# The source counts of the last 22 edge tiles are gathered by GpSimd instead of picked by TensorE and VectorE

**Trace summary.** One profiled execution on the slowest core, in us unless ns is written; L12 is line 12 of the kernel. 1 busy time (PEld: TensorE's weight loads), 2 busy tenths in 40 slices (PEclk: granted clock), 3 DMA queues, 4 the chain that ended last, 5 costly groups with the idle time before them and its releaser, 6 DMA issues.

```text
span 935.0 us, 23988 instructions
## 1 busy us (share of the span) xinstructions
PE 815.8 (87%) x6260; PEld 720.3 (77%) x6260; DVE 749.4 (80%) x4295; ACT 660.4 (71%) x2096; POOL 570.9 (61%) x605
## 2 busy tenths in 40 slices
PE   0799999999999978999998999997888788888880
PEld 0698988999999976888886989986776666666660
DVE  3799999999999987767776777768999777777770
ACT  0366767777777878888886677676777678888871
POOL 3776666666666205777736777737777777774132
PEclk9999999999999999999999999999889999999995
DMA  2534444444453235666655676665554445555431
GB/s 73 162 91 142 119 134 129 137 131 138 126 159 98 64 108 152 188 199 192 187 171 160 196 210 196 192 181 164 149 146 128 144 129 181 182 183 166 146 107 41
DMA packets 119303, 137.94 MB, mean 148 GB/s; under 512 B 21264, under 2 KB 107501, under 8 KB 119172
## 3 DMA queue, kind: packets, MB, share of 16 engines
q1 hardware_dynamic: 100356, 98.57, 33.4%
q0 software_dynamic: 18816, 37.85, 15.7%
HBM read 79.09 MB, written 57.97 MB: 147 GB/s over the span
## 4 chain that ended last, share of the span: by engine, by line
PE 73%; DVE 13%; ACT 5%; issue 3%; DMA 2%; POOL 1%; SPq 1%; ACTq 0%; DVEq 0%; POOLq 0%
PE bank L381 12%; PE bank L383 9%; PE bank L371 7%; PE bank L589 7%; PE bank L579 6%; PE bank L1101 5%; PE bank L501 4%; PE bank L492 4%; ACT dhT L397 3%; PE bank L479 2%; DVE zout L436 2%; PE bank L365 2%; PE bank L493 2%; PE bank L486 2%; PE bank L480 2%
## 5 line engine op out<-in xcount | busy, mean ns | idle before, releaser
L790 POOL DMA_INDIRECT gx<-in_x,idx x196 | 194.4, 992 | 101.5 <-DVE res L543 62.3
L790 POOL DMA_INDIRECT gx<-u_dram,idx x196 | 184.9, 944 | 90.3 <-issue 46.8
L381 PE MATMUL bank<-Ix,drT 128*128 128x129 f32 (+1 forms) x784 | 159.8, 286 | 33.0 <-ACT dhT L397 18.4
L381 PEld LDWEIGHTS bank<-Ix,drT 128*128 128x128 f32 (+1 forms) x784 | 118.3, 191 | 50.6 <-ACT dhT L397 46.2
L419 DVE BATCH_NORM_STATS2 dst<-bank 128x6 f32<-128x128 f32 x392 | 90.5, 286 | 77.9 <-PE bank L383 77.0
L383 PE MATMUL bank<-W2x,dhT 128*128 128x129 f32 (+1 forms) x784 | 151.6, 275 | 0.0
L816 POOL DMA_INDIRECT out<-same,idx x98 | 96.3, 983 | 74.7 <-SPq L465 46.9
L790 POOL DMA_INDIRECT gx<-y_dram,idx x98 | 92.5, 944 | 74.0 <-DMA y_dram<-yo 44.4
L411 ACT ACTIVATE zout<-zout,drs 128x128 f32<-128x128 f32 x392 | 126.9, 388 | 0.0
L579 PE MATMUL bank<-same,gx 128*128 128x128 f32 x588 | 118.9, 286 | 3.9 <-DMA gx<-u_dram,idx 3.9
L598 DVE SCALAR_TENSOR_TENSOR aggT<-cont,aggT,bank 128x128 f32<-128x128 bf16 x294 | 99.2, 337 | 25.5 <-PE bank L579 20.2
(11 more groups left out here) (215 smaller groups left out, 2178.9 us busy)
## 6 DMA issues: line engine op xcount, KB each, us to landing
xin<-in_x SPq DMA_DIRECT2D x130, 192.0 KB, 2.8
out<-zout SPq DMA_DIRECT2D x130, 192.0 KB
y_dram<-yo SPq DMA_DIRECT2D x98, 128.0 KB
u_dram<-uo SPq DMA_DIRECT2D x196, 64.0 KB
dst_bc<-ids_dram SPq DMA_DIRECT2D x7, 896.0 KB, 7.5
yd<-y_dram SPq DMA_DIRECT2D x98, 64.0 KB
src_bc<-ids_dram SPq DMA_DIRECT2D x7, 686.0 KB
gx<-in_x,idx POOLq DMA_INDIRECT x196
```

The lines of the kernel that those rows point to most:

```text
L381: nc.tensor.matmul(g.out[0:w, k * DC:(k + 1) * DC], drT[:, b, k * w:(k + 1) * w], Ix[:, :], start=True, stop=False)
L790: return nc.gpsimd.indirect_dma_start(to, None, table, bass.IndirectOffsetOnAxis(ap=idx[:, column, n:n + 1], axis=0))
```

**Timings so far.**

| | before |
|---|---|
| median of 3 runs | 936.71 us (935.76 to 937.23) |
| the profiled execution's own time | 936.75 us |
| its span | 935.0 us |
| TensorE busy, of the span | 815.8 us (87%) |
| VectorE busy | 749.4 us (80%) |
| ScalarE busy | 660.4 us (71%) |
| GpSimd busy | 570.9 us (61%) |
| TensorE's share of the chain that ended last | 73% |
| of that, the matmuls of the picks (line 1101) | 5% |

**Reference program.**

```python
# N = 50000 nodes, E = 12500 edges sorted by dst, D = 128
def layer0(x, src, dst):                       # edge network
    m = relu(concat([x[src], x[dst]], 1) @ W_edge + b_edge)
    rst = (1 + eps[0]) * x + segment_sum(m, dst, N)
    return relu(rst @ W1 + b1) @ W2 + b2

def graph_conv(h, W, b, src, dst):
    deg_out = clip(segment_sum(ones, src, N), 1.0)
    deg_in = clip(segment_sum(ones, dst, N), 1.0)
    h = (h * deg_out[:, None] ** -0.5) @ W
    return segment_sum(h[src], dst, N) * deg_in[:, None] ** -0.5 + b

x = layernorm(x + layer0(x, src, dst))
x = layernorm(x + relu(conv3(relu(conv2(relu(conv1(x)))))))   # out
```

**Change tried.** The picks stop behind tile 75 (`PICKS = 76`), so the last of them are at step 74 instead of 85, and the constants move with them to step 77. The synchronizing engine stores the histogram to a table in DRAM at step 35. GpSimd gathers the counts of the 22 tiles 76 to 97 from it, 128 single f32 values each, straight into their columns of `deg_out`, one such gather behind the gathers of each even tile from tile 54 on. `degrees()` waits for them.

```diff
+PICKS = 76
+ASK_FROM = T - 2 * (T - PICKS)
...
+        count_dram = nc.dram_tensor("count_dram", [HI * LO, 1], f32, kind="Internal").ap()
...
-            return [n for n in range(T) if pick_at(n) == t]
+            return [n for n in range(PICKS) if pick_at(n) == t]
...
-        CONST_AT = pick_at(T - 1) + 3
+        CONST_AT = pick_at(PICKS - 1) + 3
...
-                        if t == pick_at(i * BODY) - 5:
+                        if i * BODY < PICKS and t == pick_at(i * BODY) - 5:
                             load_hi(i)
+                if q == "edge" and t == HIST_END + 2:
+                    sp.wait_ge(S("v_tab"), 1)
+                    for a in range(2):
+                        sp.dma_start(count_dram[a * T * LO:(a + 1) * T * LO, :].rearrange("(t l) a -> t (l a)", l=LO),
+                                     tab[:, a * LO:(a + 1) * LO]).then_inc(s_counted, 16)
...
                 gather(gx[:, n % BODY, 1, :], x, DST_I, n).then_inc(gat[n % BODY], 16)
+                if n == ASK_FROM:
+                    pool.wait_ge(s_counted, 32)
+                if n >= ASK_FROM and n % 2 == 0:
+                    k = PICKS + (n - ASK_FROM) // 2
+                    gather(deg_out[:, k:k + 1], count_dram, SRC_I, k).then_inc(s_count, 16)
...
-                        if t == pick_at(i * BODY) - 2 + h:
+                        if i * BODY < PICKS and t == pick_at(i * BODY) - 2 + h:
...
                 if t == T + 3:
-                    dve.wait_ge(s_picked, T)
+                    dve.wait_ge(s_picked, PICKS)
+                    dve.wait_ge(s_count, 16 * (T - PICKS))
                     degrees()
```

More of the change, by code:

```diff
@@ L234, in build @@
         s_srt = sem("s_srt")
+        s_counted = sem("s_counted")
+        s_count = sem("s_count")
         s_pe = sem("s_pe")
@@ L323, in build @@
         HIST_END = -(-T // HIST_STEP)
-        CONST_AT = pick_at(T - 1) + 3
+        CONST_AT = pick_at(PICKS - 1) + 3
         LOOK_END = look_at(T - 1) + 2
-        assert HIST_END + 3 <= PICK_START and look_at(T - 1) + 3 <= T and pick_at(T - 1) + 3 <= T
+        assert HIST_END + 3 <= PICK_START and look_at(T - 1) + 3 <= T and pick_at(PICKS - 1) + 3 <= T
         STARTS = dense_starts()
@@ L450, in dense_load @@
                 sp.wait_ge(s_looked, T)
-                sp.wait_ge(s_picked, T)
+                sp.wait_ge(s_picked, PICKS)
             wait(sp, S("d_xT"), m - XS + 1)
@@ L1105, in prep @@
                 if t == CONST_AT:
-                    pe.wait_ge(s_picked, T)
+                    pe.wait_ge(s_picked, PICKS)
                     pe.wait_ge(s_ci, 1)
```

**Effect.** Faster: a run takes 0.92% less time than it did.

| | before | after |
|---|---|---|
| median | 936.58 us (935.76 to 937.23, 4 runs) | 927.56 us (926.77 to 929.96, 4 runs) |
| ratio, 95% interval | | 0.9908 (0.9889 to 0.9928) |
| the profiled execution's own time | 936.75 us | 927.5 us |
| its span | 935.0 us | 925.7 us |
| TensorE busy | 815.8 us | 802.2 us |

The kernel is about 9 us faster. The edge phase ends 9.4 us earlier, and the span is 9.3 us shorter, so the rest of the program only moved forward.

The account below looks back on a forecast made before the run. TensorE alone was taken to set the pace of the edge phase; eleven steps without 0.87 us of pick matmuls, with the added gathers free, gave 936.7 - 9.6 = 927.1 us, range 925.3 to 930.3 us.

Parts of the forecast that it names:

- TensorE set the pace of the steps that the change shortens: Edge phase: TensorE alone sets the pace; ending the picks eleven steps earlier removes 11 x 0.87 = 9.6 us from the path.
- The small constants and their stall cost what they did: Edge phase, behind the last pick: the small constants and their stall move eleven steps forward at unchanged cost.
- VectorE doesn't become the bound because it sheds its share too: Steps whose picks are dropped: VectorE sheds 2 x (476 + about 80) ns and so doesn't become the bound.
- The added gathers stay off the path: GpSimd, edge phase: 22 count gathers of 1.16 us fit; it falls 7.5 us behind but runs some 21 us ahead.
- The phases behind only move: Behind the edge phase: phases start from its end, so the gain of 9.6 us should arrive whole.
- The way to a slower kernel: GpSimd: count gathers hold it or its queue much longer, giving 952.6 us; slower by over 0.2% had chance 0.03.

**Why the prediction was right.**

**TensorE set the pace of the steps that the change shortens: right.** The prediction took 0.87 us off each of the 11 steps whose picks are dropped, 9.6 us, and forecast 927.1 us; the kernel took 927.56 us after 936.58 us before. The main cause of the gain is that these 11 steps fell from 3.20 to 2.33 us as their eight bf16 matmuls of 256 columns went away, and VectorE's share of the picks with them. With those matmuls alone put back, their results unused, and the small constants computed behind them again, the steps were 3.20 us once more, and the 14 steps from step 75 to step 89, which hold them, took 43.73 us, against 34.42 us after and 43.78 us before. The difference between 9.57 us (11 x 0.87) and the 9.36 us that the traces show is one step with 0.2 us of stall, at 289.6 us. Eight matmuls in 0.87 us are 109 ns each, and the granted clock was 1.00, the 2.4 GHz level.

By the Trainium skill, page "TensorE: Matmul & The Clock Gate", section "Wait — 56ns, not 53.3ns?", back-to-back matmuls start N / 2.4 GHz plus about 2.5 ns apart, which for 256 columns gives 109 ns, an estimate; the trace agrees.

**The small constants and their stall cost what they did: right.** The three steps with the stall took 8.50 us after and 8.47 us before.

**VectorE doesn't become the bound because it sheds its share too: right, and a condition of the gain.** VectorE stood right beneath TensorE, 24.06 against 25.00 us busy. With VectorE's share of the picks and the load of the source rows put back and the matmuls left out, the 14 steps took 41.91 us and the kernel 0.9993 of the time before. So the two engines' shares aren't gains to be added: dropping only the matmuls would gain 1.9 us there, dropping only VectorE's share nothing (43.73 against 43.78 us), dropping both gains 9.4 us.

The room that VectorE kept was mis-sized, though. The prediction let it shed 2 x (476 + 80) ns, 1.1 of its 3.08 us a step, which would leave some 0.36 us of a 2.33 us step free. But VectorE's records overlap. In the kernel before the two picks of a step and the instruction behind them start 0.41 and 0.40 us apart:

```profile
285.62 0.48 DVE L981 SCALAR_TENSOR_TENSOR picked<-ramp,cols,bank 128x256 bf16<-128x256 bf16 x1
...
286.03 0.48 DVE L981 SCALAR_TENSOR_TENSOR picked<-ramp,cols,bank 128x256 bf16<-128x256 bf16 x1
...
286.43 0.16 DVE L558 RECIPROCAL rs<-sd 128x2 f32<-128x2 f32 x1
```

So 0.8 us went with the picks, and in ten steps of the kernel after VectorE is busy again for 22.09 of 23.59 us, with 0.15 us a step to spare:

```profile
core 0: us, PE busy (x) PEld busy (x) DVE busy (x) ACT busy (x) POOL busy (x), PEclk, DMA share, GB/s
280.41:304.00 23.59, 23.54 (x204) 22.65 (x204) 22.09 (x138) 22.06 (x72) 17.80 (x20) 1.00 0.35 103
```

**The added gathers stay off the path: right, but by less than was said.** The prediction had 1.16 us of GpSimd for each gather, by adding only the idle time named "issue" to the busy time. A gap of 0.30 us stands before every gather; where GpSimd also waited for VectorE, the profile had put the gap down to VectorE's name, and it was left out of the 1.16. The timeline of the kernel before shows both kinds:

```profile
269.67 0.94 POOL L790 DMA_INDIRECT gx<-in_x,idx  x1 [0.30 <-issue]
271.57 1.00 POOL L790 DMA_INDIRECT gx<-in_x,idx  x1 [0.96 <-DVE res L543]
272.87 0.95 POOL L790 DMA_INDIRECT gx<-in_x,idx  x1 [0.30 <-issue]
```

The least spacing is 0.94 + 0.30, some 1.25 us from start to start, so the four row gathers of two tiles and one count gather take at least 6.25 us, not 5.8, of the 6.40 us that TensorE takes for two tiles. In the mean over 180 to 270 us of the kernel after, where single gathers take up to 1.39 us, it was some 6.46 us, so GpSimd had nothing to spare. The lead carried it, as the kernel before with only the gathers and the store of the histogram added shows: 43.79 us for the 14 steps and 0.9993 of the time. Behind the last pick TensorE takes 4.65 us for two tiles, so GpSimd falls behind by 6.25 - 4.65 = 1.6 us, 10.4 us over the 13 tiles that it still had to ask for, and not 7.5. The prediction had GpSimd nine steps, 21 us, ahead of TensorE there and kept 13.5 us of it. The traces show 8.5 us between the end of the last tile's gathers (313.35 us) and its first use (321.89 us), and once the rows' time to land is taken off, 4.9 us were left. With 11 more gathers the last tile's gather started 12.5 us later, TensorE's work on that tile 7.5 us later, and the kernel took 0.9957 of the time before instead of 0.9908. The forecast gain arrived whole, but both margins under it, VectorE's and GpSimd's, were thinner than reckoned.

**The phases behind only move: right.** `degrees()` ran 9.4 us earlier and the span shrank by 9.3 us.

**The way to a slower kernel did not occur.** It was that a gather of 4-byte counts holds GpSimd much longer than a gather of rows; with 1.16 us of each of the 22 on the path the kernel would have taken 952.6 us. In the kernel after a count gather holds GpSimd for 945 ns in the median, as a gather of rows does (944 to 972 ns on average over the phases), and it delayed nothing as long as the lead lasted.

One thing stays open: with the matmuls put back alone the whole kernel took 0.9974 of the time before (0.9954 to 0.9993), slightly less than its restored steps explain. The traced execution reached these steps 0.7 us earlier; where the rest comes from is not shown.

**What to carry to other kernels.**

Before work is moved off the engine that sets the pace, look at the one just beneath: here each engine's share of the picks was worth 0 to 1.9 us alone and 9.4 us together. When an engine with idle time takes the work, reckon its cost from start to start in a stretch where it waits for nothing, since a gap hides inside a longer wait for another engine; and check its lead at the point where the pace quickens, not only where the work is added. A record's duration on VectorE overstates what its removal frees: 476 ns stood for 0.40 us here. A gather's cost on GpSimd went by the number of gathers, not by the bytes, so gathering 128 single values took four matmuls off TensorE (0.44 us) and one pick off VectorE (0.4 us) for 1.25 to 1.35 us of GpSimd, whose spare time that used up.

**What the runs showed of the hardware.**

- In the kernel after, an indirect gather of 128 values of 4 B held GpSimd for 940 to 1390 ns (median 945), one of 128 rows of 512 B for 944 to 972 ns on average, both with a gap of 0.30 us before them when issued back to back.
- A pick on VectorE in the kernel before, a record of 476 ns and an accumulator read of 81 ns, took 0.40 us from start to start.
- With 11 more gathers, the last row gather was recorded from 324.87 to 325.82 us, and TensorE was released by it at 329.4 us, 3.6 us after the recorded end. By the Trainium skill, page "Perfetto Trace Analysis", section "DMA Instruction — SWDGE (GPSIMD)", the recorded end is where the last descriptor is generated and not where the data have moved; the trace agrees. The page "DMA: Bandwidth & Descriptors" of the Trainium skill, section "Anatomy of one DMA — SWDGE (gpsimd) path", has a fixed cost of about 2.0 us for one such DMA, whatever its bytes; here 4.5 us passed from the record's start to the release and 3.6 us from its end, and the measurement decides.
- In the same run TensorE stood idle for 3.3 us in that wait and came back at half clock; it was busy without a gap from 329.4 us on and at full clock again from 335.4 us. Its windows show the level; the idle stretch itself is the first row:

```profile
core 0: us, PE busy (x), PEclk, DMA share, GB/s
...
326.00:329.40 3.40, 0.12 (x2) 0.81 0.63 182
329.40:331.40 2.00, 1.98 (x9) 0.50 0.00 0
331.40:333.40 2.00, 2.00 (x10) 0.50 0.19 66
333.40:335.40 2.00, 2.00 (x13) 0.62 0.04 8
335.40:338.00 2.60, 2.26 (x17) 1.00 0.15 50
```

A granted clock of 0.50 is the 1.2 GHz level: four output matmuls took 0.85 us there, 0.45 us otherwise. A late gather cost this tile more than its wait.
